# Mix and quantised ffn in one stage, gate and up with tokens on partitions

**Trace summary.** One profiled execution on the slowest core, in us unless ns is written; L12 is line 12 of the kernel. 1 busy time (PEld: TensorE's weight loads), 2 busy tenths in 40 slices (PEclk: granted clock), 3 DMA queues, 4 the chain that ended last, 5 costly groups with the idle time before them and its releaser, 6 DMA issues. The chain is left out here.

```text
span 3915.0 us, 50036 instructions
## 1 busy us (share of the span) xinstructions
PE 3241.3 (83%) x18903; PEld 2207.2 (56%) x18903; DVE 2108.1 (54%) x3699; ACT 1524.7 (39%) x2657; POOL 1535.3 (39%) x1461
## 2 busy tenths in 40 slices
PE   7899976888996769999964999988999993477775
PEld 3343433333333458888844888777888882355553
DVE  3445444888774434444435444565444445777664
ACT  1222212777772124444421444333444443533332
POOL 2333332222213465566644434444434331244442
PEclk8899986999997789999986999999999996688887
DMA  3000000000002035566652101210100103000000
GB/s 104 1 1 1 1 1 9 4 1 1 1 1 74 22 120 193 191 200 201 195 156 72 38 23 35 75 44 22 44 22 28 38 6 140 1 6 9 9 9 14
DMA packets 134097, 206.54 MB, mean 53 GB/s; under 512 B 10810, under 2 KB 64911, under 8 KB 132708
## 3 DMA queue, kind: packets, MB, share of 16 engines
q1 hardware_dynamic: 116452, 152.98, 11.8%
q0 software_dynamic: 17408, 50.38, 4.3%
HBM read 161.29 MB, written 42.04 MB: 52 GB/s over the span
## 5 line engine op out<-in xcount | busy, mean ns | idle before, releaser
L1951 POOL TENSOR_SCALAR d_P<-d_P,d_rv 128x128 f32<-128x128 f32 (+3 forms) x256 | 276.6, 1092 | 550.1 <-DVE d_rv L1854 550.0
L980 DVE TENSOR_REDUCE b_mx<-ps 128x2 f32<-128x1024 f32 x256 | 309.4, 1223 | 82.2 <-PE ps L803 75.2
L902 ACT ACTIVATE b_PT<-ps 128x512 f32<-128x512 f32 x512 | 291.5, 597 | 79.5 <-PE ps L814 69.6
L1474 POOL TENSOR_TENSOR x_wl<-x_wr,x_wh 128x1024 fp32r<-128x1024 f32 x96 | 227.4, 2392 | 185.1 <-ACT x_wh L1398 185.0
L1754 ACT ACTIVATE d_P<-ps,d_nb 128x128 f32<-128x128 f32 (+3 forms) x256 | 135.3, 529 | 259.0 <-DVE d_nb L1848 255.0
L814 PE MATMUL ps<-b_QT,b_KT 128*128 128x512 bf16 x512 | 197.5, 389 | 27.0 <-ACT b_PT L902 25.3
L1352 PE MATMUL ps<-d_xh,d_wh 128*128 128x512 f32 x512 | 214.3, 419 | 1.6 <-DVE d_xl L1823 1.6
L2406 POOL TENSOR_TENSOR f_it<-f_g,f_u 128x256 f32<-128x256 f32 x128 | 123.7, 973 | 220.4 <-ACT f_g L2279 211.1
L1861 DVE TENSOR_TENSOR d_PTl<-ps,d_PTh 128x384 fp32r<-128x384 f32 (+1 forms) x192 | 114.7, 598 | 166.2 <-ACT d_PTh L1761 166.2
L1353 PE MATMUL ps<-d_xl,d_wh 128*128 128x512 f32 x512 | 203.1, 397 | 0.0
L1354 PE MATMUL ps<-d_xh,d_wl 128*128 128x512 f32 x512 | 202.4, 395 | 0.0
(11 more groups left out here) (350 smaller groups left out, 8767.7 us busy)
## 6 DMA issues: line engine op xcount, KB each, us to landing
x_wr<-in_L_ffn_w SPq DMA_DIRECT2D x32, 1024.0 KB, 7.6
eoscr<-x_eo SPq DMA_DIRECT2D x32, 1024.0 KB, 5.4
x_wr<-in_L_ffn_w SPq DMA_DIRECT2D x32, 512.0 KB, 8.4
d_w<-in_L_attn_W_Q SPq DMA_DIRECT2D x32, 256.0 KB, 3.2
d_w<-in_L_attn_W_K SPq DMA_DIRECT2D x32, 256.0 KB, 4.4
d_w<-in_L_attn_W_V SPq DMA_DIRECT2D x32, 256.0 KB, 5.0
d_wo<-in_L_attn_W_O SPq DMA_DIRECT2D x16, 512.0 KB, 3.7
X<-in_x SPq DMA_DIRECT2D x4, 1024.0 KB, 13.8
```

The source lines that it names most:

```text
L902: e.activation(M.PT[:, half, y, h, :], ps[:, 4 + y, :], ACT.Exp, scale=0.25).then_inc(S["b_ex"], 1)
L980: e.tensor_reduce(M.mx[:, r % 2, c0:c0 + 2], ps[:, 2 * (t % 2):2 * (t % 2) + 2, :], AX.X, ALU.max).then_inc(S["b_mx"], 1)
L1474: e.tensor_tensor(M.wl[:, z, k:k + 2, :], W.wr[:, z, k:k + 2, :], M.wh[:, z, k:k + 2, :].bitcast(F32), ALU.subtract).then_inc(S["x_wl"], 1)
L1951: e.tensor_scalar(P, P, M.rv[:, y, q:q + 1], None, ALU.mult).then_inc(S["d_nm"], 1)
```

**Old kernel.**

- median of 3 runs: 3917.59 us (3915.03 to 3918.65)
- profiled execution: 3917.06 us, its span 3915.0 us
- busy in the span: PE 3241.3, DVE 2108.1, ACT 1524.7, POOL 1535.3 us
- stages before the mix: 0 to about 3263 us
- mix: first load 3263.83, last settle from 3370.95 us
- ffn: first operation 3373.03, last residual add 3912.20 us

**Task.**

```python
x = x + xattn(ctx_512, layernorm(x), W, b)   # 0.6*sigmoid(si + sj + b) + 0.4*layernorm(x); si, sj = ctx @ Wi, ctx @ Wj
x = x + ffn(layernorm(x), w_gate, w_up, w_down)
# act_quant(v): per token, v scaled by 128/max|v|, rounded, clipped, scaled back
# weight_quant(w): round(w / mean|w|) clipped to -1, 0, 1, times mean|w|
gate = act_quant(x) @ weight_quant(w_gate).T          # 512 -> 2048
up   = act_quant(x) @ weight_quant(w_up).T            # 512 -> 2048
inter = silu(gate) * up
out  = act_quant(fwht(inter)) @ weight_quant(w_down).T # Walsh-Hadamard over 2048, then 2048 -> 512
```

**Change tried.** Mix and ffn become one stage, `tail`, without a drain between them. The context and the two tiny tensors are loaded first. The mix per tile has two operations on VectorE: x·a + c with a = 1 + 0.4·rstd and c = -0.4·rstd·mean, which GpSimd prepares for each batch in three tiny operations (`ab`), and the add of the sigmoid. The down weight is loaded once the gate weight is settled, into the same raw buffer; its absolute sums, rounding and settling happen inside steps 0 and 1 of the ffn. Buffers of the ffn (`it`, `itT`, `yb`, `qi`, `qiT`) lie over the raw weights.

Gate and up now have the quantised tokens stationary (`qT`) and 512 weight columns streaming, so outputs have tokens on partitions, 4 chunks of 512 features a tile. The token's scale is then a value per partition: ScalarE applies it inside Silu, VectorE inside one product with up. `dg`, `R` and GpSimd's product are gone. The Hadamard needs features on partitions, so each chunk of `it` gets four fp32 transposes (16 a tile) and a ScalarE eviction to `itT`. LayerNorm and rounding are done for one tile at a time. Three PSUM banks (4 to 6) are shared in rotation by four kinds of uses, in an order held by `TailOrder`; each use waits for the eviction of the third use before it. Tile i gets levels in step i+2 and `down` in i+3.

```diff
+class TailOrder:
+    def place(self, n, k):
+        own, tr = n < NT, 1 <= n <= NT
+        out = []
+        if k == 0 and 0 <= n - 3 < NT:
+            out += [("q", n - 3, 0), ("q", n - 3, 1)]
+        if k == 1 and tr:
+            out.append(("t", n - 1, 3))
+        if k in (3, 5, 7) and own:
+            out.append(("t", n, k // 2 - 1))
+        if k == 5 and n + 1 < NT:
+            out.append(("in", n + 1))
+        if k in (3, 4, 6, 7) and tr:
+            out.append(("h", n - 1, (3, 4, 6, 7).index(k)))
+        return out
...
+def tail_sp(e, S, a, M, G, out):
...
+    e.dma_start(M.cT[:, :, :], a["ctxT"].rearrange("b p n -> p b n")).then_inc(S["e_ctx"], 16)
...
+    load(0, "wgT")
+    load(1, "wuT")
+    e.wait_ge(S["e_set"], 4)
     load(2, "wdT")
...
+def tail_pe(e, S, M, G):
...
+    def gate(i, c, w):
+        u = 4 * i + c
...
+        if u >= 2:
+            e.wait_ge(S["f_g2" if w == 0 else "f_it"], u - 1)
+        for k in range(4):
+            t = e.matmul(ps[:, 2 * w + c % 2, :], M.qT[:, i % 2, k, :], M.wb[w][:, k, 512 * c:512 * c + 512], start=k == 0, stop=k == 3)
...
+    for n in range(NT + 3):
+        for k in range(8):
+            if n < NT:
+                gate(n, k // 2, k % 2)
+            if n == 1 and k == 0:
+                total(2)
+            if k == 2 and 0 <= n - 3 < NT:
+                down(n - 3)
+            for use in O.uses[n, k]:
+                spare(use)
+def tail_act(e, S, M, G):
...
+    def gate(i, c):
...
+        e.activation(M.g2[:, c % 2, :], ps[:, c % 2, :], ACT.Silu, scale=M.am[:, i, 3:4]).then_inc(S["f_g2"], 1)
...
+    for n in range(NT + 3):
+        for k in range(8):
+            if n < NT and k % 2 == 0:
+                gate(n, k // 2)
+            if n == 0 and k % 2 == 1:
+                absum(2, k // 2)
+            if n == 1 and k % 2 == 1:
+                settle(2, k // 2)
+            if k == 4 and n + 1 < NT:
+                small(n + 1)
+            for use in O.uses[n, k]:
+                spare(use)
+            if k == 6 and 0 <= n - 2 < NT:
+                shrink(n - 2)
+def tail_dve(e, S, M, G):
...
+    def gate(i, c):
...
+        e.scalar_tensor_tensor(out=M.it[:, i % 2, 512 * c:512 * c + 512], in0=ps[:, 2 + c % 2, :], scalar=M.am[:, i, 4:5], in1=M.g2[:, c % 2, :],
+                               op0=ALU.mult, op1=ALU.mult).then_inc(S["f_it"], 1)
...
+    for b in range(3):
+        mix(b)
+    scale(0)
+    for h in range(4):
+        quant(0, h)
+    mix(3)
+    scale(1)
+    for h in range(4):
+        quant(1, h)
+    small(0)
+    for n in range(NT + 3):
+        for k in range(8):
+            if 0 <= n - 2 < NT:
+                if k < 3:
+                    level(n - 2, k)
+                if k == 3:
+                    peak(n - 2)
+                if k == 5:
+                    shrink(n - 2)
+            if n < NT and k % 2 == 1:
+                gate(n, k // 2)
+            if k == 3 and 0 <= n - 3 < NT:
+                down(n - 3)
+            if k == 3 and n + 1 < NT:
+                small(n + 1)
+            if n == 1 and k == 0:
+                scale(2)
+            if n == 1 and k % 2 == 1:
+                quant(2, k // 2)
```

More of the change, by code:

```diff
@@ L2038, in mix_pe, with absum @@
     e.wait_ge(S["e_wj"], 1)
[L2040 to L2063, removed]
+    for b in range(B):
+        mix(b)
+    total(0)
+    total(1)
+    spare(("in", 0))
+    for n in range(NT + 3):
[9 more added lines that the diff above has]
+def tail_act(e, S, M, G):
+    ps, O = G.ps, TAIL
+    def absum(j, q):
+        if q % 2 == 0:
+            e.wait_ge(S[f"e_w{j}{q // 2}"], 16)
+        e.activation(flat(M.wb[j][:, :, :])[:, 2048 * q:2048 * q + 2048], M.raw[:, raw_slot(j), 2048 * q:2048 * q + 2048], ACT.Abs,
+                     accum_out=M.ws4[:, j, q:q + 1]).then_inc(S["e_abs"], 1)
     def mix(b):
@@ L2079, in mix_act @@
     mix(0)
     absum(0, 0)
+    absum(0, 1)
     mix(1)
-    absum(0, 1)
+    absum(0, 2)
+    absum(0, 3)
+    mix(2)
     absum(1, 0)
-    settle(0)
-    mix(2)
     absum(1, 1)
-    absum(2, 0)
-    settle(1)
+    for h in range(4):
+        settle(0, h)
     mix(3)
-    absum(2, 1)
-    settle(2)
-def mix_dve(e, S, M, W, G):
-    ps, dv = G.ps, Own(S["dve"])
+    absum(1, 2)
+    absum(1, 3)
+    for h in range(4):
+        settle(1, h)
+    small(0)
+    spare(("in", 0))
+    for n in range(NT + 3):
+        for k in range(8):
+            if n < NT and k % 2 == 0:
[10 more added lines that the diff above has]
+                shrink(n - 2)
@@ L2101, in mix, with tail_pool @@
+def tail_pool(e, S, M, G):
+    po = Own(S["pool"])
     def mix(b):
[L2102 removed]
+        ln_rstd_pool(e, S, G, range(4 * b, 4 * b + 4), b + 1)
         e.wait_ge(S["ln_rstd"], b + 1)
[L2104 to L2107, removed]
[L2108 to L2111 removed]
@@ L2159, in ffn_order @@
-def ffn_order(gate, part, down, prep):
-    prep(0, 0)
-    prep(0, 1)
-    for n in range(NT + 4):
-        for k in range(8):
-            if n < NT:
-                gate(n // 2, 8 * (n % 2) + k)
-            if k % 2 == 0 and 0 <= n - 2 < NT:
-                part(n - 2, k // 2)
-            if k % 2 == 1 and 0 <= n - 3 < NT:
-                part(n - 3, 4 + k // 2)
-            if k == 4 and 0 <= n - 4 < NT:
-                down(n - 4)
-            if k in (0, 5) and n % 2 == 1 and n + 1 < NT:
-                prep((n + 1) // 2, 0 if k == 0 else 1)
@@ L2427, in build, with rstd @@
+    def rstd(i):
+        e.wait_ge(S["ln_var"], B + i + 1)
+        e.tensor_tensor(G.rs[:, i:i + 1], G.ve[:, i:i + 1], G.nhalf[:, 0:1], ALU.pow).then_inc(S["ln_rstd2"], 1)
+    for b in range(B):
+        mix(b)
+    rstd(0)
+    for n in range(NT + 3):
+        for k in range(8):
+            if 0 <= n - 2 < NT and k < 3:
+                level(n - 2, k)
+            if k == 3 and n + 1 < NT:
+                rstd(n + 1)
 def build(nc, a, out, hscr, eoscr, slotscr):
```

555 lines of the change are left out of this document (261 added, 294 removed).

**Effect.** New time over old: 0.9753, so faster.

The changed kernel takes 3823.74 us (median of 4 runs, 3811.4 to 3830.05), the one before, beside it, 3918.01. The ratio is 0.9753 with a 95% interval of 0.9737 to 0.9769, so faster by 94 us. The forecast was 3828, from 3793 to 3872. The profiled execution took 3811.4 us, with a span of 3810.0.

A forecast was written before the change was run, and what follows sets the result against it. Mix was VectorE's; the ffn an in-order ring of VectorE and TensorE, neither full. Head to 3401.3, 13 periods of 27.7 (25.8 plus 1.9 clock), then the end: span 3825.8, time 3828 us, range 3793 to 3872.

The forecast's parts named there:

- to the first gate: Start of the tail through loads, mix and quantising to the first gate matmul: 84.5 us, the gate at 3348.3.
- from there to level 0 of tile 0: Iterations 0 and 1 of the ffn, with the down weight's quantising and settling in the chain: 53 us.
- 13 periods, the first without residual: Iterations 2 to 14 of the ffn at 27.7 us each, less 0.7 as iteration 2 has no residual.
- iteration 15: Ffn iteration without LayerNorm, set by TensorE: 20.4 us.
- iteration 16: Ffn iteration set by VectorE: three contended levels 9.2, then peak, residual and shrink 6.0; 15.2 us.
- from level 0 of tile 15 to the end: Iteration 17, 15.2 us with 0.1 of waiting for `down`, then 14.2 from the last shrink to the end.
- the clock: TensorE's idle once a tile drops its clock to half for a time: 1.9 us a period, bounds 0 and 3.0.
- the ring: In-order queues of VectorE and TensorE waiting on each other in the ffn: period 25.8 us at full clock.
- the signs: Profile marks listed in advance, such as VectorE waiting some 4 us a tile for ScalarE's last Hadamard eviction.
- Rival (a): Idle harmless, levels contend less or head shorter: period 24.3 to 26.6, time 3784 to 3814 us; chance 0.18.
- Rival (c): Half clock lingers, VectorE also waits for `down`, or Abs reloads tables: period 29.3 to 33.5, 3849 to 3904; chance 0.22.
- Rival (d): TensorE stays at 1.2 GHz through the stage and becomes the bound, from period 34.6, the break-even; chance 0.05.

The follow-up runs named there:

- e6_loads_back: Changed kernel with the gate weight load issued ahead of the context's small loads again, as in the kernel before; 3833.0 us, ratio to before 0.9773.
- e5_settle_late: Changed kernel with the settle of the down weight's quarters placed behind the next Silu and evictions in iteration 1; 3808.6 us, ratio to before 0.9708.
- the fillers: Changed kernel with unused work while TensorE waits for the rounded tile, from tile 3: 22 matmuls (3796.2 us) or 80 transposes (3800.0 us).
- r1_again: The changed kernel run once more, unaltered, as base for the other runs; 3819.8 us, ratio to before 0.9742.
- e8_tr_twice: Changed kernel with each of the 16 new fp32 transposes a tile done twice into the same place; 3821.6 us, ratio to before 0.9748.
- e3_fill_tr: Changed kernel with 80 unused bf16 transposes while TensorE waits for the rounded tile, from tile 3; 3800.0 us, ratio to before 0.97.
- e11_round: Changed kernel with levels on VectorE alone, settle behind Silu, next tile's transposes late, its rounding ahead of shrink on ScalarE; 3761.6 us, ratio to before 0.9587.
- e1_levels: Changed kernel with VectorE doing all 2048 columns of each Hadamard level and GpSimd none; 3785.4 us, ratio to before 0.965.
- e4_ln_late: Changed kernel with the next tile's LayerNorm one gate later on VectorE, its rounding and transposes at the iteration's end; 3774.1 us, ratio to before 0.9627.
- e7_all: Changed kernel with three edits together: levels on VectorE alone, LayerNorm one gate later, settle behind the Silu in iteration 1; 3758.7 us, ratio to before 0.9578.

**Why the prediction was right.**

By its own steps, from the start of the tail:

| step | forecast | measured |
|---|---|---|
| to the first gate | 84.5 | 83.8 |
| from there to level 0 of tile 0 | 53.0 | 48.7 |
| 13 periods, the first without residual | 359.4 | 352.4 |
| iteration 15 | 20.4 | 20.07 |
| iteration 16 | 15.2 | 17.82 |
| from level 0 of tile 15 to the end | 29.5 | 29.5 |
| tail | 562.0 | 552.3 |

**Head.** The wait for the small loads was 6.0, forecast 5; a batch of four mixes took 9.7, forecast 10.2, because GpSimd's three tiny operations took 0.6 and not 1.0; VectorE waited 2.16 for the last absolute sums, forecast 2.2. Before, the first gate came 119.7 us after the first load, so 36 us of the gain lie here, and e6_loads_back shows that 11 of them are the order of the loads. How the other 25 divide between the affine form, the stage end and wd's quantisation, which moved, no run tells apart. Behind the first gate the tail is 63 us shorter than before; the lost wait for `down` is read from the traces, but no run puts the old order or the old layout back alone, so their shares are not shown.

**Iterations 0 and 1.** The chain was the right one (settle, Silu, gate), confirmed by e5_settle_late, but its length was overstated by 4.3 us. The forecast took the settle's place as given; that place alone cost 10 us. Abs beside Silu loaded no table: one load of 1.28 stands at the first Silu and none after it.

**Period.** Forecast 25.8 at full clock and 1.9 for the clock; the fillers measured 25.5 and 1.8. The sum hides that the clock's share is not fixed: in r1_again the periods settle at 27.3 from above, and e8_tr_twice settles at the same value with 0.43 more on the ring. TensorE's idle was 5.13 (forecast 5.2). Of the signs one missed: VectorE's wait for the last Hadamard eviction is 2.04, not some 4, because the late clock shows one place earlier, in the 3.3 at the gate (1.49 with fillers). Levels 0 and 1 were 3.09 and 2.96 (forecast 3.06), level 2 2.66 where 2.2 was taken inside bounds of 1.7 and 3.03. The `down` wait went, as walked. TensorE's 20.6 us a tile was 20.2; a group of the new transposes is 0.43 apart from the next, where 0.47 was taken.

**End.** Iteration 16 cost 2.6 more: level 0 of tile 15 waited 2.46 for an eviction, which on ScalarE stands behind the 1.9 us shrink of tile 14. The forecast took that iteration as VectorE's alone. The other deviations (0.7, 4.3, 7.0 and 0.3) go the other way, and all together make the 9.7 between 562.0 and 552.3. The median lies nearer the forecast, 4.3 below it: the profiled execution is the shortest of the four, and of the two traced ones its tail starts 10.8 us ahead of the other's (r1_again). So the nearness of 4.3 is in part luck: the 9.7 by which the tail was overstated is partly made up by when the stages ahead end, which the forecast did not treat.

**Rivals.** Rival (a) named three causes: harmless idle fell, as fillers gained 1.8 us a tile, and so did cheaper levels, but a head below the walk came true, by 5.0 us up to level 0 of tile 0. Rival (c) did not occur, since the clock was back before the second Hadamard group (1.89). Rival (d), half clock throughout, fell at 0.91 over four periods of the ffn, and e3_fill_tr took its mechanism away for transposes among matmuls.

**What the forecast undervalued.** It priced the idle at 1.9 us a tile and left it there. The idle was a matter of order: moving LayerNorm by one gate took it from 5.1 to 2.2 us and gave 46 us, where filling it gave 20 to 24.

**What to carry over.**

Where two in-order queues form a ring, walk them: busy sums put neither engine at its limit here, and what set the period was the place of one LayerNorm in a queue, as the place of the settle set iteration 1. When one wait has been mended, name the next before counting the gain: the levels' 1.7 us a tile were worth 3.4 by themselves and nothing in the steady periods once TensorE closed the ring, and e11_round mended a wait that was not on the ring. Price an idle gap of TensorE with its slow start, and ask whether two engines that share work on SBUF run side by side or in turns before splitting it.

**What the hardware showed that was not expected.**

- VectorE and GpSimd took turns on the levels, instruction by instruction. A level of 2048 columns took 3.09 us on both and 2.40 on VectorE alone.
- The length of the last idle does not alone decide whether the clock falls. Behind 3.64 us (e1_levels) it fell in 2 of 13 periods, behind 3.96 (e8_tr_twice) and 5.13 (changed) in each period from the second on, with a gate group of 1.91 or 1.92, and behind 1.30 + 0.92 (e4_ln_late, e7_all) in 9 and 7 of 13. The falls are not scattered: in e4_ln_late five slow periods stand in a row, then three fast ones, then four slow ones. When the idle comes may thus matter beside how long it is. No run tests that, and what decides is left open.
- 80 transposes of 128x128 bf16 among matmuls took 4.63 us and kept the granted clock at 1.00 as well as 22 matmuls of 512 columns did.
- The untouched stages ahead ended up to 20 us apart between executions of kernels that are identical there. The cause was not looked into.
